# Rows 1 to 5 of an attention and feed-forward kernel: loop or straight code

**Profile.** The page is one execution under the profiler, slowest core; times in us unless marked ns, Lnnn a source line. Parts: engine busy times, 40 slices in busy tenths (PEclk is TensorE's granted clock), DMA queues, the critical chain, the costliest instruction groups (busy, mean ns, idle before and its releaser), DMA issues.

```text
span 593.6 us, 13815 instructions
## 1 busy us (share of the span) xinstructions
PE 560.4 (94%) x4844; PEld 336.1 (57%) x4844; DVE 466.8 (79%) x603; ACT 417.0 (70%) x572; POOL 304.2 (51%) x285
## 2 busy tenths in 40 slices
PE   7697799899999999999999999999999999899896
PEld 6555356555565556655565556555565557454353
DVE  5856678688878888788888889788879888688742
ACT  3724566589757887688758886688758886688563
POOL 3146332766548563856457553856457653455220
PEclk9988899899999999999999999999999999999999
DMA  8790438424593718633583729543673529530201
GB/s 273 201 255 17 108 111 178 123 67 98 172 222 56 160 68 214 163 91 71 177 213 57 156 86 204 155 98 63 187 204 62 117 95 202 153 55 2 71 4 38
DMA packets 55120, 74.91 MB, mean 126 GB/s; under 512 B 5680, under 2 KB 28208, under 8 KB 55088
## 3 DMA queue, kind: packets, MB, share of 16 engines
q1 hardware_dynamic: 55088, 74.47, 50.2%
HBM read 40.90 MB, written 33.03 MB: 125 GB/s over the span
## 4 chain that ended last, share of the span: by engine, by line
PE 69%; DMA 16%; issue 4%; DVE 3%; SPq 3%; ACT 2%; POOL 2%; POOLq 0%; DVEq 0%; ACTq 0%
PE o_bank L1243 16%; PE dense L1269 16%; PE st_bank L1210 12%; PE dense L1313 11%; PE s_bank L1227 9%; DMA resid<-in_L_attn_x 6%; DMA out<-resid 4%; DMA k_spread<-qk_parts 3%; PE dense L1253 3%; SPq L589 2%; ACT probs L829 1%; DVE neg_max L990 1%; DMA probs<-in_L_attn_qkv_w 1%; POOL resid L792 1%; POOL qk_parts L749 1%
## 5 line engine op out<-in xcount | busy, mean ns | idle before, releaser
L990 DVE TENSOR_REDUCE neg_max<-s_bank 128x2 f32<-128x1024 f32 x250 | 304.9, 1219 | 72.2 <-PE s_bank L1227 70.2
L829 ACT ACTIVATE probs<-st_bank 128x1024 f32<-128x1024 f32 x250 | 256.6, 1026 | 121.0 <-PE st_bank L1210 118.1
L1243 PE MATMUL o_bank<-probs,v_ones 128*32 128x512 f32 x1024 | 137.2, 608 | 0.1
L1210 PE MATMUL st_bank<-q_stack,k_stack 50*128 50x512 f32 x500 | 117.9, 465 | 8.1 <-ACT probs L829 7.7
L1210 PEld LDWEIGHTS st_bank<-q_stack,k_stack 50*128 50x128 f32 x500 | 48.0, 185 | 132.4 <-ACT probs L829 82.2
L1227 PE MATMUL s_bank<-k_stack,q_stack 48*128 48x512 f32 x500 | 109.3, 431 | 5.2 <-DMA k_stack<-k_spread 3.3
L736 POOL TENSOR_TENSOR hid_tl<-gated,hid_th 128x512 fp32r<-128x512 f32 x48 | 61.8, 1287 | 36.9 <-ACT hid_th L929 36.9
L730 POOL TENSOR_TENSOR gated<-gated,hid 128x512 f32<-128x512 f32 x48 | 61.8, 1287 | 33.2 <-DVE gated L1012 20.4
L1269 PE MATMUL dense<-xn_th,w_uh 64*128 64x512 f32 x176 | 57.8, 408 | 7.1 <-DVE max_tl L1025 5.8
L1269 PE MATMUL dense<-xn_tl,w_uh 64*128 64x512 f32 x176 | 62.5, 395 | 0.0
L1269 PE MATMUL dense<-xn_tl,w_gh 64*128 64x512 f32 x176 | 62.5, 395 | 0.0
(11 more groups left out here) (152 smaller groups left out, 901.5 us busy)
## 6 DMA issues: line engine op xcount, KB each, us to landing
q_stack<-q_spread SPq DMA_DIRECT2D x64, 192.0 KB, 4.9
k_stack<-k_spread SPq DMA_DIRECT2D x64, 192.0 KB, 5.4
q_spread<-qk_parts SPq DMA_DIRECT2D x16, 512.0 KB, 5.2
k_spread<-qk_parts SPq DMA_DIRECT2D x16, 512.0 KB, 6.0
q_spread<-qk_parts SPq DMA_DIRECT2D x16, 256.0 KB, 5.4
k_spread<-qk_parts SPq DMA_DIRECT2D x16, 256.0 KB, 2.0
resid<-in_L_attn_x SPq DMA_DIRECT2D x16, 256.0 KB, 4.2
out<-resid SPq DMA_DIRECT2D x15, 256.0 KB, 2.2
```

Of the source, the lines that this page charges most:

```text
L829: nc.scalar.activation(probs[:, s % 2, 2 * half:2 * half + 2, :], transposed_bank(row, s, half)[:, :, :], ACT.Exp, scale=SCALE).then_inc(e ...
L990: nc.vector.tensor_reduce(neg_max[:, g % 2, :, NT * pair + qt], score_bank(row, half)[:, :, :], AX_X, ALU.max, negate=True).then_inc(max_d ...
L1210: done = nc.tensor.matmul(transposed_bank(row, s, half)[:, r, :], k_stack[rows, pair, P * kt:P * (kt + 1)], q_stack[rows, pair, :], start= ...
L1243: done = nc.tensor.matmul(o_bank[32 * j:32 * (j + 1), :], v_ones[:, kt, 8 * (g // 2) + 2 * j + g % 2, :], probs[:, (s - 1) % 2, j, :], sta ...
```

**Starting point.**

| | before |
|---|---|
| median of 3 runs | 593.22 us |
| the profiled execution: its own time, its span | 595.35 us, 593.6 us |
| TensorE (PE) busy | 560.4 us, 94% |
| VectorE (DVE) busy | 466.8 us, 79% |
| ScalarE (ACT) busy | 417.0 us, 70% |
| GpSimd (POOL) busy | 304.2 us, 51% |
| granted TensorE clock, mean | 0.985 |
| instructions recorded | 13815 |
| DMA of data (q1) | 74.47 MB, 50.2% of 16 engines |
| DMA of instructions (q8 and q14) | 21 and 11 packets, 0.34 and 0.09 MB |

**Task.**

```python
xn  = _layernorm(x)                                     # x: (8, 512, 256)
qkv = xn @ qkv_w + qkv_b                                # 16 heads of 16 channels
attn = softmax(einsum('bnhd,bmhd->bhnm', q, k) * scale)
a   = einsum('bhnm,bmhd->bnhd', attn, v) @ proj_w + proj_b
wg, wu, wd = (w.astype(float32) / 127 for w in (w_gate, w_up, w_down))
f   = (silu(xn @ wg.T) * (xn @ wu.T)) @ wd.T            # hidden size 768
out = x + a + f
```

**Change tried.** The loop over rows 1 to 5 is gone in the streams of all engines, and each of these rows is written out like the others. `row.at` is a number everywhere, and so is the target of every wait. `row.like`, by which the code chooses what a row contains, becomes the row's own number instead of 1; the functions give the same content for rows 1 to 5.

```diff
@@ def rows_of(engine, step):
     step(Row(-1, -1))
-    step(Row(0, 0))
-    with engine.Fori(1, ROWS - 2) as b:
-        step(Row(b, 1))
-    step(Row(ROWS - 2, ROWS - 2))
-    step(Row(ROWS - 1, ROWS - 1))
-    step(Row(ROWS, ROWS))
+    for b in range(ROWS + 1):
+        step(Row(b, b))
@@ in the stream of TensorE
             def rows_from_0(exact):
-                step(Row(0, 0), exact)
-                with pe.Fori(1, ROWS - 2) as b:
-                    step(Row(b, 1), exact)
-                step(Row(ROWS - 2, ROWS - 2), exact)
-                step(Row(ROWS - 1, ROWS - 1), exact)
-                step(Row(ROWS, ROWS), exact)
+                for b in range(ROWS + 1):
+                    step(Row(b, b), exact)
```

**After the run.** Change in run time: +1.2%.

The kernel became slower: median 600.08 us (597.45 to 607.77) against 593.46 us of the kernel before in the same sessions; the ratio is 1.0115, with a 95% interval of 1.0084 to 1.0145. The profiled execution took 599.63 us, with a span of 597.8 us (595.35 and 593.6 us before).

What follows compares the result with a forecast made beforehand. TensorE was taken to bound the changed rows. From 593.2 us, 1.0 us for branches and loop entry and 1.3 us for constants in waits were taken off, giving 590.9 us, range 587.5 to 594.5 us.

Steps and rivals of the forecast that it cites:

- TensorE bounds the changed rows: Rows 1 to 5: TensorE is busy in nearly every slice, so only delays to its instruction stream or its waits count.
- Four branches back at 0.23 us each: Loop over rows 1 to 5: TensorE's row border takes 3.54 us with a branch, 3.31 without; four save about 0.9 us.
- The 0.1 us for entering the loop: Start of the loop over rows 1 to 5: not entering it saves perhaps 0.1 us more.
- Constants in place of registers worth 1.3 us over five rows: Waits in rows 1 to 5: four steps take 14.91 us with registers, 14.85 with constants; 0.4%, carried over, is 1.3 us.
- I expect fetching five more rows of straight code to cost nothing: Rows 1 to 5 written out: fetching costs nothing, since row 6, code executed once, shows no starvation in four steps.
- The strongest way to the other side: Rows 1 to 5: instruction transfers share DMA engines, TensorE stalls about 1.5 us per row, near 599 us; slower by over 1%: 0.08.
- the four steps: Row 6, 480.49 to 495.34, 14.85 us: code executed once, said to show no starvation.

**Why the prediction was wrong.**

The forecast was 590.9 us, 0.4% faster; measured were 600.08 us, slower by 1.15%. The main cause is shown: TensorE's straight code brings 19 further instruction packets of 16 KB (40 against 21 in all, and 19 against none between 200 and 465 us). They fall on a chain of transfers that TensorE already waits for once in each row: the spread of q and k to DRAM, the loads of the stacks, the store of the last row's second half, the load of x into its place, the addition of the bias and that of the down product, which frees the bank for the up and gate products of step 11. With only TensorE written out the kernel took 601.46 us, ratio 1.0115; with only the other four engines written out, 592.33 us, ratio 0.9979. With the load of x taken off the chain, into a buffer of its own, loop and straight code took 585.57 and 586.42 us.

- That TensorE bounds the changed rows, so that only a delay of its stream counts: right, though it leaves out that TensorE waits once in each row for a chain of transfers, 0.6 to 1.0 us in rows 3 to 5 of the loop. A chain that already is waited for passes on further delay. The recorded text ahead of the prediction has TensorE busy for 90% or more in every one of the slices 11 to 37, but slice 35, from 504.6 to 519.4 us, is an 8, and there lies the wait of row 6:

```profile
PE   7697799899999999999999999999999999899896
```

- Four branches back at 0.23 us each: right. The border from row 4 to row 5, from the last step's scores to the next row's first product of values, went from 3.54 to 3.31 us. The 0.1 us for entering the loop was a guess that no run shows.
- Constants in place of registers worth 1.3 us over five rows: far too large. Four steps of row 5 went from 14.91 to 14.87 us. Between one step 11 and the next the straight kernel gained about 0.3 us over each of the four borders with a branch back, by the starts of the same weight loads in both traces, and nothing over the border from row 5 to row 6. That is 1.2 us, and the branches take 0.9 us of it, so some 0.3 us is left for the constants.
- "I expect fetching five more rows of straight code to cost nothing", from four steps of row 6 that showed no starvation: this step failed. It looked at the wrong place twice. It took no starvation of an engine for no cost, while the cost lies in the transfers; and it compared four steps, when row 6, which runs fresh code behind the loop, waits at its step 11 for 2.16 us, where the looped rows 3 to 5 wait 0.61, 1.02 and 0.66 us. The DMA view by stretch would have shown that the loop fetched nothing between 200 and 465 us, so that the change adds fetches to rows that had none.
- The strongest way to the other side, more code sharing the DMA engines with spreads and stacks, and TensorE losing 1.5 us a row, ending near 599 us: this is what happened, in mechanism and about in size, except that the other four engines' code cost nothing (ratio 0.9979). Five rows took 7.2 us longer in the profile, 1.4 us each. It was given a chance of 0.08, and the four steps were the only evidence named against it.

A part of the loss comes second hand. In row 5 the wait of 2.3 us at step 11 was followed by a stretch at half the clock. The view by stretch of the kernel after (us, then busy of PE, PEld, DVE, ACT, POOL, clock, DMA share, GB/s):

```profile
443.80:447.20 3.40, 3.40 (x19) 1.74 (x19) 1.70 (x6) 1.52 (x2) 2.68 (x4) 0.51 0.24 81
447.20:457.00 9.80, 9.76 (x78) 5.28 (x72) 7.79 (x10) 6.72 (x11) 7.61 (x8) 1.00 0.46 83
```

There TensorE ran at 1.2 instead of 2.4 GHz for 3.4 us, and the lag against the kernel before grew from 2.2 us at the weight load of step 11 to 3.6 us at the row's end. That happened after one of the long waits of rows 1 to 6 in this execution, not after the others. With TensorE alone written out it happened at the waits of 2.4, 2.7 and 2.8 us in rows 1, 2 and 3, for 13.6 us in all. With the loop kept for rows 1 to 3 and TensorE's rows 4 and 5 written out, it happened at the wait of 2.8 us in row 1, for 6.8 us, and again at that of row 6. The longest stretch of each, first with TensorE alone written out, then with the loop kept to row 3:

```profile
240.30:247.10 6.80, 6.26 (x28) 3.31 (x28) 3.46 (x9) 1.62 (x2) 6.06 (x7) 0.50 0.13 50
...
174.40:181.20 6.80, 6.14 (x28) 3.18 (x28) 3.67 (x9) 1.62 (x2) 6.06 (x7) 0.50 0.12 44
```

The kernel before has no such stretch from the store in row 1 to that in row 6. TensorE was busy for 90% or more of these stretches, so as an estimate each cost half its length: 1.7 of the 7.2 us lost in the five rows with all engines written out, 6.8 of the 10.6 us with TensorE alone, 3.4 of the 5.7 us with the loop kept to row 3. What is left, 5.5, 3.8 and 2.3 us, comes with 19, 19 and 10 further packets. The last kernel took 600.97 us for half the further packets, and this is how far its profile explains it; the rest of its time against the expected 594.5 to 598.5 us stays open.

The Trainium skill, Runtime: NRT & Kernel Launch, under "Instruction fetch mechanics", says that code streams in blocks of 16 KiB and that crossing a block is mostly hidden. The trace agrees for TensorE's own stream, where with the early load the straight code took 329.9 us from step 11 of row 1 to that of row 6 and the loop 329.5 us, and shows what is not hidden: the block's transfer beside other transfers. The other engines' packets were of 8 KB (0.08 MB in 10). The same section of the Trainium skill warns that a taken branch to code outside two blocks stalls for a fetch. Here the measurement says otherwise: the loop's branch back over a row of some 78 KB of code (19 packets for four further rows) cost 0.23 us, and no instruction packet was seen in later iterations. The same section of the Trainium skill also gives 128 KiB for TensorE's instruction memory, which one row fits into.

**What to carry to other kernels.**

Before unrolling a loop of TensorE, look at the instruction queues of the DMA view by stretch: a loop that fetches nothing in its later iterations leaves the DMA engines to the data, and straight code takes them back in pieces of 16 KB. That matters only where a transfer already ends a wait of the bounding engine, so look for one short wait in every row, and price the change there and not in steps that no transfer gates. Giving such a chain slack, here by one buffer that lets a load start before a store has landed, was worth 1.4% in the loop kernel and brought straight and looped code within 0.1% of each other. Then look for the next chain that TensorE waits for: the straight kernel still waited 0.6 and 1.2 us in two rows for small loads behind a spread.

**What the runs showed of the hardware.**

- TensorE's loop over a body of about 1,200 weight loads and matmuls ran rows 2 to 5 with no instruction packet on its queue in the view from 200 to 465 us; with straight code there were 19 in the same stretch.
- Instruction packets of 16 KB took 0.5% of the DMA engines' time in all. With one in flight, it took 4.1 us in the median from the issue of a spread of 256 KB to that of the load that waits for it (4 cases), instead of 2.2 us (20 cases), while most engines had long finished.
- The same 16 KB as 32 small data packets moved that time by 0.2 us.
- A branch back of the loop cost TensorE 0.23 us. Waits against registers instead of constants cost some 0.3 us in all over four rows.
- At some waits of TensorE of 2.3 to 2.8 us, but not at every one (not at 3.0 us in row 1 of the kernel after), the granted clock fell to 0.5 for 3.4 or 6.8 us; at the waits of 0.6 to 1.2 us in rows 1 to 5 of the kernel before it stayed at 1.00.
